# Joining the second head stage to the block of experts, moving two weight folds beside the first rotation, and four small moves

## The chip, the cores and the metric

The program runs on all 8 cores of one Trainium2 chip, two cores for each of 4 batch rows. The metric is the device time of the slowest core in microseconds. The engines are named PE (TensorE), ACT (ScalarE), DVE (VectorE), POOL (GpSimd) and SP (SyncE, which issues most transfers).

## What the kernel computes

Two transformer layers on `x` of shape (4, 512, 256): causal attention over the 512 positions of a batch row, with 16 heads (8 pairs) and low-rank (latent) queries and keys, multiplied in each layer by the silu of a feed-forward branch:

```python
x = L0_attn_x
xn = _layernorm(x, axis=-1)
s = _L0_attn_ref(xn, ...)
g = _silu(_L0_ffn_ref(xn, ...))
x = x + s * g
xn = _layernorm(x, axis=-1)
s = _L1_attn_ref(xn, ...)
g = _silu(_L1_ffn_ref(xn, ...))
x = x + s * g
```

`_L0_ffn_ref` is a mixture of 7 experts (top 2) and a shared one. `_L1_attn_ref` normalises its latents (root mean square, `c_q` of rank 192 and `c_kv` of rank 64), and has one rotated key shared by its heads. `_L1_ffn_ref` takes its weights from a table of 16 values by index.

## The kernel before

Each core computes layer 0 for all 512 positions of its batch row and layer 1 for its own 256 queries. Products are made of three matmuls of split operands, high by high, low by high and high by low (`matmul3`, L82 to L84). A program is a row of stages, each with its SBUF tensors, PSUM banks, semaphores and a block of five engine functions that run side by side. `Stage.__exit__` (L110) clears a stage's semaphores and puts a barrier of all engines behind it, unless the stage has `last=True`; the exit of a block is a barrier of its own (the rows with L113 and L116).

The stages in order are: `start` and head stage 0 (`heads` with layer 0, stage "hd0"), the experts (`experts`, stage "moe"), whose block ends in `between`, the head stage of layer 1 (`heads` with layer 1, stage "hd1"), and `finish` (stage "fi"), with the table's feed-forward part and the output.

A **fold** is the preparation of one pair's weights: PE multiplies two up projections to one matrix in the latent space (L392) and value by output weights (L397), ACT copies the high parts (L403, L405, L407) and DVE subtracts the low parts (L412, L415, L418). Layer 1 needs 8 folds. They stand in `between`, by turns in two pairs of PSUM banks, filling the waits of the norm: fold 4 and 5 around the sums of squares (L1514, L1517), 6 before and 7 after the transposes of the values (L492). DVE in `between` rotates the shared key (L1609, L1611), casts the mask, copies the core's own columns of `x` with `take(X)` (L1593, L1596), does fold 4, then CQ (L1619) and KV (L1622), the normalised latents, and the low part QL (L1626). POOL adds the rotated halves of the key (L1633, L1634).

In `heads`, the order of each engine's work is written by hand, pair by pair. For pair p, `queries(p)` on PE makes the latent queries and the rotated part (L82 to L84); ACT copies the first (L955, L956); `turns(p)` on DVE rotates the second (L1026 to L1035) and, in layer 0, POOL adds the halves (L1128). `scores(h, i)` (L875, L879), `maxes` (L1041), `exps` (L961), `turn` (the transposes, L896), `copy_turned` (L970, with L969 for the inverse sums) and `values` (L904) follow. In head stage 0, fold p + 2 of layer 0 runs inside the loop as well.

In `finish`, PE does six pieces of up and gate matmuls with `down(m - 2)` behind each, then `project` (24 matmuls by output half) twice and the last two `down`s:

```python
            project(nc, st, o_ps[0][:], 0).then_inc(s.attended, 1)
            down(IT - 2)
            project(nc, st, o_ps[1][:], 1).then_inc(s.attended, 1)
            down(IT - 1)
```

ACT applies silu (L1698), DVE multiplies both halves (L1717), then adds `own.X` to both (L1720), and SP stores each half (L1726).

## Time and profile before

| what | us |
|---|---|
| median of 3 runs | 395.29 (394.8 to 395.48) |
| the profiled execution | 399.42 |
| span of its slowest core (core 3) | 397.6 |
| spans of the others | 389.8 to 396.4 |
| start and first rotation (core 3) | 0 to 26.0 |
| head stage 0 | 26.0 to 158.3 |
| experts with `between` | 159.4 to 287.9 |
| head stage 1 | 289.9 to 371.6 |
| final stage | 372.4 to 397.6 |

The page lists busy time by engine (PE 345.2, DVE 281.2, ACT 224.0, POOL 177.2 us); a share over the span mixes stages with different limits, so a stage is read by itself: the windows give the busy time of each engine in a stretch and the granted clock of PE (1.00 is 2.4 GHz, 0.50 is 1.2 GHz). In a timeline a bracket tells how long the engine had been idle before an operation and what released it.

### The profile page before, as it was taken

Reading aid. Unit: us, or ns where it says so; the run is one execution under the profiler, and the core shown is the slowest. Engines: PE = TensorE matmul, PEld = TensorE weight load, DVE = VectorE, ACT = ScalarE, POOL = GpSimd, SP = SyncE. Lnnn points to the kernel's source line nnn. Section 1 sums busy time; section 2 is a strip of 40 time slices with the busy share of each in tenths; the row PEclk is TensorE's granted clock in tenths of the full one; section 3 lists DMA queues with packets and bytes.
Section 4 is the critical chain, followed back from the end, with each engine's and each line's share of the span. In section 5 each row is a group of like instructions: output and inputs, shape, how many; then the busy total and the mean of one; then the engine's idle time right before and its main releaser. Section 6 shows DMA issues by size and latency. Waiting matters only on the chain. (4 is left out here: it accounts for less than half of the span.)

```text
span 397.6 us, 5882 instructions; the slowest of 8 cores (389.8 to 397.6 us)
## 1 busy us (share of the span) xinstructions
PE 345.2 (87%) x1772; PEld 247.7 (62%) x1772; DVE 281.2 (71%) x603; ACT 224.0 (56%) x569; POOL 177.2 (45%) x192
## 2 busy tenths in 40 slices
PE   5778889987988966999996997989669999998795
PEld 4555556654655633776775875768455667764695
DVE  2878988989798682028979798569727788887131
ACT  3734585684665754348191826546524788888320
POOL 1086434877768831519797862002000245554000
PEclk9889999999899889899999888888567888888888
DMA  6521030230610210423635542234000001100000
GB/s 187 175 68 47 21 109 17 79 108 1 201 26 17 43 42 2 137 78 134 203 132 158 149 130 76 68 106 146 0 2 0 15 28 32 43 22 20 2 1 27
DMA packets 16983, 28.33 MB, mean 71 GB/s; under 512 B 3156, under 2 KB 9520, under 8 KB 16824
## 3 DMA queue, kind: packets, MB, share of 16 engines
q1 hardware_dynamic: 15080, 26.04, 21.7%
q10 hardware_dynamic: 1872, 1.92, 1.8%
q8 instruction: 14, 0.23, 0.2%
q14 instruction: 17, 0.14, 0.1%
HBM read 27.63 MB, written 0.32 MB: 70 GB/s over the span
## 5 line engine op out<-in xcount | busy, mean ns | idle before, releaser
L319 POOL TENSOR_SCALAR all_lut_leaf<-all_lut_bit,all_lut_steps,all_lut_table 128x288 f32<-128x288 int32 x96 | 60.2, 642 | 37.5 <-DVE all_lut_bits L310 34.7
L961 ACT ACTIVATE hd_probs<-hd_s_ps,hd_negmax 128x128 f32<-128x128 f32 (+2 forms) x96 | 51.6, 544 | 35.1 <-DVE hd_negmax L1041 34.2
L342 DVE COPY_PREDICATED all_lut_leaf<-all_lut_bits,all_lut_leaf 128x576 f32<-128x576 uint8 (+2 forms) x50 | 52.1, 1053 | 7.3 <-POOL all_lut_leaf L319 3.6
L1041 DVE TENSOR_REDUCE hd_negmax<-hd_s_ps 128x1 f32<-128x128 f32 (+2 forms) x96 | 44.6, 502 | 11.8 <-PE hd_s_ps L879 6.5
L896 PE MATMUL hd_t_ps<-all_identity,hd_probs 128*128 128x128 f32 x256 | 43.6, 297 | 9.9 <-ACT hd_probsT L970 9.6
L896 PEld LDWEIGHTS hd_t_ps<-all_identity,hd_probs 128*128 128x128 f32 x256 | 31.3, 151 | 26.4 <-issue 20.3
L970 ACT ACTIVATE hd_probsT<-hd_t_ps 128x128 f32<-128x128 f32 (+1 forms) x64 | 25.4, 431 | 24.1 <-PE hd_t_ps L896 24.1
L355 POOL TENSOR_TENSOR all_lut_weights_lo<-all_lut_leaf,all_lut_weights_hi 128x288 fp32r<-128x288 f32 x15 | 12.2, 815 | 46.3 <-ACT all_lut_weights_hi L347 46.3
L1132 POOL TENSOR_TENSOR head_outputs<-head_outputs_unsplit,head_outputs 128x512 fp32r<-128x512 f32 (+1 forms) x14 | 19.6, 1398 | 18.6 <-ACT head_outputs L976 18.3
L875 PE MATMUL hd_s_ps<-at0i_KE,hd_QE 128*128 128x128 f32 (+3 forms) x64 | 23.6, 479 | 3.1 <-POOL at0i_KO L1128 2.2
L875 PE MATMUL hd_s_ps<-at0i_KO,hd_QO 128*128 128x128 f32 (+3 forms) x64 | 23.0, 468 | 2.6 <-ACT hd_probs L961 2.6
L1384 DVE SCALAR_TENSOR_TENSOR moe_UL<-moe_up_ps,moe_b_up,moe_UH 128x512 fp32r<-128x512 f32 x16 | 11.2, 741 | 19.9 <-ACT moe_UH L1334 19.9
L904 PE MATMUL hd_o_ps<-hd_probsT,at0i_V 128*64 128x512 f32 (+3 forms) x128 | 20.6, 468 | 1.4 <-ACT hd_probsT L970 1.4
L1347 ACT ACTIVATE moe_GH<-moe_G 128x512 fp32r<-128x512 f32 x16 | 9.7, 632 | 18.5 <-DVE moe_G L1408 18.5
L961 ACT ACTIVATION_READ_ACCUMULATOR hd_probs<-hd_s_ps,hd_negmax 128x1 f32 x96 | 19.1, 199 | 0.0
L875 PE MATMUL hd_s_ps<-at_KE,hd_QE 128*128 128x256 f32 (+1 forms) x32 | 16.4, 599 | 2.6 <-DVE hd_QO L1035 2.3
L82 PE MATMUL moe_down_ps<-moe_GH,moe_hi_down 128*128 128x512 f32 x32 | 14.5, 452 | 4.5 <-DVE moe_GL L1413 4.5
L1240 POOL TENSOR_TENSOR moe_lo_up<-at_moe_raw_up,moe_hi_up 128x512 fp32r<-128x512 f32 x8 | 11.3, 1409 | 15.9 <-ACT moe_hi_up L1328 15.9
L904 PEld LDWEIGHTS hd_o_ps<-hd_probsT,at0i_V 128*64 128x64 f32 x128 | 9.0, 144 | 13.6 <-issue 10.7
L970 ACT ACTIVATE probsT<-hd_t_ps 128x256 f32<-128x256 f32 (+1 forms) x32 | 14.7, 482 | 4.7 <-PE hd_t_ps L896 4.4
L1408 DVE TENSOR_TENSOR moe_G<-moe_UP,all_gate 128x512 f32<-128x512 f32 x16 | 17.0, 1103 | 0.1
L1128 POOL TENSOR_TENSOR hd_QE<-all_gate,hd_RS 64x512 f32<-64x512 f32 x7 | 11.1, 1580 | 12.8 <-DVE hd_RS L1029 12.0
(305 smaller groups left out, 985.4 us busy)
## 6 DMA issues: line engine op xcount, KB each, us to landing
weights_to_fold<-in_fold SPq DMA_DIRECT2D x8, 640.0 KB, 5.1
at0i_stage_fold<-in_fold SPq DMA_DIRECT2D x8, 448.0 KB, 5.2
...
```

Source lines behind the costliest of these rows:

```text
L82: nc.tensor.matmul(out, w_hi, x_hi, start=first, stop=False)
L319: nc.gpsimd.tensor_scalar(g["leaf"][:, i, :], g["bit0"][:], g["steps"][:, i:i + 1], g["table"][:, 2 * i:2 * i + 1], ALU.mult, ALU.add).the ...
L342: nc.vector.copy_predicated(at[:, part, 0, :], mask, at[:, part, gap, :]).then_inc(lut.level_done, width // 2 if level == 1 else 1)
L355: nc.gpsimd.tensor_tensor(g["LL"][:, cols], g["leaf"][:, 0, :], plain(g["LH"][:, cols]), ALU.subtract).then_inc(lut.lo, 1)
L875: nc.tensor.matmul(out, q[:, p % 2, i * P:(i + 1) * P], kk[:, p % st.kbuf, 0:SEES[i] * P], start=True, stop=False)
L896: mm = nc.tensor.transpose(t_ps[i % 2][:, j * P:(j + 1) * P], PR[:, h % BACK, starts[i] + j, :], ident[:])
L904: mm = nc.tensor.matmul(o_ps[e * LAT:(e + 1) * LAT, FIRST[j] * P:NQ], st.V[:, j, :], PT[:, e, j, FIRST[j] * P:NQ], start=j == 0, stop=j == ...
L961: nc.scalar.activation(PR[:, h % BACK, starts[i]:starts[i + 1], :], score(h, i).rearrange("p (j n) -> p j n", j=SEES[i]), ACT.Exp, bias=NM ...
L970: nc.scalar.activation(PT[:, h % 2, 0:SEES[i], i * P:(i + 1) * P], t_ps[i % 2][:, 0:SEES[i] * P].rearrange("p (j n) -> p j n", j=SEES[i]), ...
L1041: nc.vector.tensor_reduce(NM[:, h % BACK, i:i + 1], score(h, i), AX.X, ALU.max, negate=True).then_inc(s.max_done, 1)
L1132: nc.gpsimd.tensor_tensor(st.outs.lo[:, p, :], scaled(p), plain(st.outs.hi[:, p, :]), ALU.subtract).then_inc(s.o_lo, 1)
L1408: V.tensor_tensor(G[:, m, :], UP[:, m, :], SG[:, m, :], ALU.mult).then_inc(s.glu_done, 1)
```

## The change

1. *The merge.* `heads` gives back its five engine functions. For layer 0 they run in a block of their own as before; for layer 1 they are called in the block of `experts`, behind those of `between`, with the PSUM banks of the experts and SBUF memory above theirs. The stage "hd1" is gone, and "moe" and "at0" have `last=True`. So between `between` and the queries of layer 1 no barrier and no clearing is left, and between head stage 1 and `finish` the block's exit alone. What the barrier ordered is now waited for by semaphore: q_lo and folds 0 to 4 before `queries(0)`, the keys and the mask before `scores(0, 0)`, folds 6 and 7 before their banks are written, V before `turn(0, 0)`.
2. *The folds.* Folds 6 and 7 of layer 1 move on PE from around the transposes to behind `queries(0)`; on ACT behind its copies of pair 0, on DVE behind `turns(0)`. Fold 6 has a third pair of banks. On ACT fold 5 moves behind QH, KE and KO, on DVE behind QL.
3. *Four small moves.* The first pair's key sums in head stage 0 go from POOL to DVE, and each of the first two heads' scores waits for its own half alone. ACT's part of a fold in head stage 0 goes from before the copies of the transposes to between their halves. `take(X)` goes from `between` to the start of DVE's part in `finish`. The second `project` goes behind the last `down`, and product, sum and store of the first output half run by themselves.

```diff
-        with Stage(nc, "at0") as outer:
+        with Stage(nc, "at0", last=True) as outer:
...
-            heads(nc, a, g, lut, None, 1, st)
...
+        attention = heads(nc, a, g, lut, None, 1, later, k.part("hd1"), Over(nc, "hd1", above).sb, banks=banks, folded=closing)
...
             closing.tensor(pe)
+            attention.tensor(pe)
...
+        s_ps, t_ps, pj_ps, o_ps = (banks[5], banks[6], banks[7]), banks[2:4], banks[0:2], banks[4][:, 0:NQ]
...
-                  spare_ps=banks[2:4], spare=(1, 3, 5, 7), ps=banks[0:2])
+                  (banks[0:2], banks[2:4], banks[6:8]), (0, 1, 0, 1, 0, 1, 2, 1))
...
         folds.tensor(nc, pe, 5, 5)
-        folds.tensor(nc, pe, 6, 6)
         pe.wait_ge(s.kv_ready, 1)
         turn_values(nc, pe, k, KV, g["ident"], v_ps).then_inc(s.v_ready, 1)
+
+    def tensor_latents(pe):
+        pe.wait_ge(s.q_lo, 1)
+        pe.wait_ge(folds.sem.wabs_copied, 5)
+        pe.wait_ge(folds.sem.wvo_copied, 5)
+
+    def tensor_late(pe):
+
+        pe.wait_ge(s.rms_logs_ready, 1)
+        folds.tensor(nc, pe, 6, 6)
         folds.tensor(nc, pe, 7, 7)
...
+            if i == 0 and layer == 0 and h < 2:
+                pe.wait_ge(s.qn_copied, 1)
+                pe.wait_ge(s.rp_done, h + 1)
+                pe.wait_ge(s.keys_done, h + 1)
+                pe.wait_ge(opened.latent_copied, h + 1)
...
         nc.vector.tensor_copy(g["own_mask_b"][:], own_mask)
-        take(g["X"], own.X, 1)
         folds.vector(nc, dve, 4, 4)
...
             project(nc, st, o_ps[0][:], 0).then_inc(s.attended, 1)
             down(IT - 2)
+            down(IT - 1)
             project(nc, st, o_ps[1][:], 1).then_inc(s.attended, 1)
-            down(IT - 1)
```

The orders below are excerpts; rows in between that are alike are left out at "...".

PE from the sums of squares on, before (`moe_up_ps` holds the folds, `moe_gate_ps` the values turned by L492, `hd_pj_ps` the queries):

```order
L1517 MATMUL moe_down_ps<-be_squares,all_ones 128x256 x2
L392 MATMUL moe_up_ps<-weights_to_fold_51 128x64 x4
L397 MATMUL moe_up_ps<-weights_to_fold_51 64x256 x2
L392 MATMUL moe_up_ps<-weights_to_fold_51 128x64 x4
L397 MATMUL moe_up_ps<-weights_to_fold_51 64x256 x2
L492 MATMUL moe_gate_ps<-all_identity,beside_folds 128x128 x4
L392 MATMUL moe_up_ps<-weights_to_fold_51 128x64 x4
L397 MATMUL moe_up_ps<-weights_to_fold_51 64x256 x2
L113 UNCONDITIONAL_BRANCH
L827 UNCONDITIONAL_BRANCH
L82 MATMUL hd_pj_ps<-at_latent_q_hi,at_w_latent_hi 128x256
```

and with the change (the queries now go to `moe_up_ps`, the scores to `moe_gate_ps`):

```order
L1557 MATMUL moe_down_ps<-be_squares,all_ones 128x256 x2
L397 MATMUL moe_up_ps<-weights_to_fold_51 128x64 x4
L402 MATMUL moe_up_ps<-weights_to_fold_51 64x256 x2
L497 MATMUL moe_gate_ps<-all_identity,beside_folds 128x128 x4
L82 MATMUL moe_up_ps<-at_latent_q_hi,at_w_latent_hi 128x256
...
L397 MATMUL moe_down_ps<-weights_to_fold_51 128x64 x4
L402 MATMUL moe_down_ps<-weights_to_fold_51 64x256 x2
L397 MATMUL moe_up_ps<-weights_to_fold_51 128x64 x4
L402 MATMUL moe_up_ps<-weights_to_fold_51 64x256 x2
L890 MATMUL moe_gate_ps<-at_KE,hd_QE 128x256
```

The two branches are gone, and folds 6 and 7 stand between the 12 query matmuls and the first scores.

DVE from the cast of the mask on, before (`be_CQ` is CQ, `beside_folds` in L1622 is KV, `at_latent_q_lo` is QL):

```order
L1612 CAST all_own_mask_bf<-loaded_ahead 128x512
L1593 COPY at_own_x<-all_x 128x2x128 x2
L1596 COPY_PREDICATED at_own_x<-loaded_ahead,all_x 128x2x128 x2
L412 TENSOR_TENSOR at_w_latent_lo<-moe_up_ps,at_w_latent_hi 128x256
L415 TENSOR_TENSOR at_folded<-moe_up_ps,at_folded 128x256
L418 TENSOR_TENSOR at_plain_lo<-weights_to_fold_51,at_plain_hi 128x256
L1619 SCALAR_TENSOR_TENSOR be_CQ<-be_CQ,be_qnorm,be_rms_rstd 128x256 x2
L1622 SCALAR_TENSOR_TENSOR beside_folds<-beside_folds,loaded_ahead,be_rms_rstd 128x512
L412 TENSOR_TENSOR at_w_latent_lo<-moe_up_ps,at_w_latent_hi 128x256
...
L1626 TENSOR_TENSOR at_latent_q_lo<-be_CQ,at_latent_q_hi 128x512
```

and with the change:

```order
L1676 CAST all_own_mask_bf<-loaded_ahead 128x512
L417 TENSOR_TENSOR at_w_latent_lo<-moe_up_ps,at_w_latent_hi 128x256
...
L1682 SCALAR_TENSOR_TENSOR be_CQ<-be_CQ,be_qnorm,be_rms_rstd 128x256 x2
L1685 SCALAR_TENSOR_TENSOR beside_folds<-beside_folds,loaded_ahead,be_rms_rstd 128x512
L1688 TENSOR_TENSOR at_latent_q_lo<-be_CQ,at_latent_q_hi 128x512
L417 TENSOR_TENSOR at_w_latent_lo<-moe_up_ps,at_w_latent_hi 128x256
...
L1049 TENSOR_TENSOR hd_RS<-moe_up_ps,loaded_ahead 128x256
L1050 TENSOR_TENSOR all_gate<-moe_up_ps,loaded_ahead 128x256
```

The copies are gone from here, QL stands ahead of fold 5, and the rotation (L1049) follows fold 5 directly.

ACT in head stage 0 at one of the six places where a fold stands among the copies, before:

```order
L403 ACTIVATE at0i_w_latent_hi<-hd_fold_ps 128x128
L405 ACTIVATE folded_50<-hd_fold_ps 128x256
L407 ACTIVATE at0i_plain_hi<-at0i_stage_plain 128x384
L969 ACTIVATE head_outputs_unsplit<-hd_t_ps 8x128
L970 ACTIVATE hd_probsT<-hd_t_ps 128x128
L970 ACTIVATE hd_probsT<-hd_t_ps 128x2x128
L970 ACTIVATE hd_probsT<-hd_t_ps 128x3x128
```

and with the change:

```order
L988 ACTIVATE head_outputs_unsplit<-hd_t_ps 8x128
L989 ACTIVATE hd_probsT<-hd_t_ps 128x128
L989 ACTIVATE hd_probsT<-hd_t_ps 128x2x128
L408 ACTIVATE at0i_w_latent_hi<-hd_fold_ps 128x128
L410 ACTIVATE folded_50<-hd_fold_ps 128x256
L412 ACTIVATE at0i_plain_hi<-at0i_stage_plain 128x384
L989 ACTIVATE hd_probsT<-hd_t_ps 128x3x128
```

The fold's three copies moved behind the copies of the first half of the transposes.

## Rows read from the trace of the kernel before

**Rows 1.** Windows by stage, core 3: instructions counted behind each x.

```profile
core 3: us, PE busy (x) PEld busy (x) DVE busy (x) ACT busy (x) POOL busy (x), PEclk, DMA share, GB/s
...
281.00:290.00 9.00, 5.82 (x26) 4.03 (x25) 4.57 (x11) 4.42 (x10) 0.00 (x0) 0.50 0.00 0
290.00:300.00 10.00, 7.72 (x31) 6.04 (x32) 4.09 (x13) 2.08 (x6) 0.00 (x0) 0.61 0.01 2
...
327.00:345.00 18.00, 18.00 (x107) 12.48 (x106) 15.62 (x43) 15.36 (x43) 9.91 (x12) 0.81 0.12 33
```

**Rows 2.** Timeline of the stage between: start, us, engine, line, operation, [idle before].

```profile
267.93 0.49 DVE L1593 COPY at_own_normed<-all_gate 128x256 f32<-128x256 f32 x2
...
275.89 1.56 DVE L1593 COPY at_own_x<-all_x 128x256 f32<-128x256 f32 x2
...
276.45 1.18 PE L392 MATMUL moe_up_ps<-weights_to_fold 128*128 128x64 f32 x8
...
277.16 1.42 POOL L1634 TENSOR_TENSOR at_KO<-beside_folds 64x512 f32<-64x512 f32 x1
277.17 0.84 ACT L1558 ACTIVATE be_rms_rstd<-be_rms_rstd 128x768 f32<-128x768 f32 x1
...
280.12 0.87 DVE L1619 SCALAR_TENSOR_TENSOR be_CQ<-be_CQ,be_qnorm,be_rms_rstd 128x256 f32<-128x256 f32 x2
280.92 0.74 DVE L1622 SCALAR_TENSOR_TENSOR beside_folds<-beside_folds,loaded_ahead,be_rms_rstd 128x512 f32<-128x512 f32 x1
...
282.58 0.68 DVE L1626 TENSOR_TENSOR at_latent_q_lo<-be_CQ,at_latent_q_hi 128x512 fp32r<-128x512 f32 x1
...
282.94 1.12 PE L492 MATMUL moe_gate_ps<-all_identity,beside_folds 128*128 128x128 f32 x4
...
283.84 1.81 PE L392 MATMUL moe_up_ps<-weights_to_fold 128*128 128x64 f32 x8
...
285.58 1.12 PE L397 MATMUL moe_up_ps<-weights_to_fold 128*64 128x256 f32 x4
...
287.51 0.41 DVE L418 TENSOR_TENSOR at_plain_lo<-weights_to_fold,at_plain_hi 128x256 fp32r<-128x256 f32 x1
```

**Rows 3.** Timeline of head stage 1, its first queries and scores.

```profile
289.89 0.55 PE L82 MATMUL hd_pj_ps<-at_latent_q_hi,at_w_latent_hi 128*128 128x256 f32 x1 [3.18 <-PEq L116]
...
295.07 0.79 PE L875 MATMUL hd_s_ps<-at_KE,hd_QE 128*128 128x256 f32 x2 [2.28 <-DVE hd_QO L1035]
...
295.72 0.40 PE L82 MATMUL hd_pj_ps<-at_latent_q_hi,at_w_latent_hi 128*128 128x256 f32 x1
```

**Rows 4.** Timeline, from head stage 1 to the final stage.

```profile
371.14 0.42 DVE L1066 TENSOR_TENSOR head_outputs<-hd_o_ps,head_outputs 128x256 fp32r<-128x256 f32 x1 [3.56 <-ACT head_outputs L979]
...
372.42 0.39 PE L82 MATMUL fi_gu_ps<-at_own_normed_hi,all_lut_weights_hi 128*128 128x256 f32 x1 [1.74 <-PEq L116]
```

**Rows 5.** Timeline, the end of the final stage.

```profile
393.06 0.66 ACT L1698 ACTIVATE at_own_gate<-fi_d_ps 128x256 f32<-128x256 f32 x2 [7.09 <-PE fi_d_ps L84]
393.89 0.75 DVE L1717 TENSOR_TENSOR at_own_gate<-at_own_gate,fi_o_ps 128x256 f32<-128x256 f32 x2 [7.48 <-ACT at_own_gate L1698]
394.56 0.76 DVE L1720 TENSOR_TENSOR at_own_gate<-at_own_gate,at_own_x 128x256 f32<-128x256 f32 x2
```

**Rows 6.** Timeline, the first pair's key sums and maximum in head stage 0.

```profile
22.96 1.26 POOL L1128 TENSOR_TENSOR at0i_KE<-st_rotated,hd_RS 64x512 f32<-64x512 f32 x1
...
24.29 1.46 POOL L1128 TENSOR_TENSOR at0i_KO<-st_rotated,hd_RS 64x512 f32<-64x512 f32 x1
...
27.22 0.62 DVE L1041 TENSOR_REDUCE hd_negmax<-hd_s_ps 128x1 f32<-128x128 f32 x2 [0.58 <-PE hd_s_ps L877]
```

**Rows 7.** Timeline at one fold in head stage 0, then line 403: who waited (us, times).

```profile
98.13 0.25 ACT L969 ACTIVATE head_outputs_unsplit<-hd_t_ps 8x128 f32<-8x128 f32 x1
98.28 0.52 ACT L970 ACTIVATE hd_probsT<-hd_t_ps 128x128 f32<-128x128 f32 x2
...
98.68 1.73 PE L896 MATMUL hd_t_ps<-all_identity,hd_probs 128*128 128x128 f32 x7 [1.40 <-ACT hd_probsT L970]
...
  DVE at0i_w_latent_lo L412: 3.0, 5
```

More of the change, by code:

```diff
@@ L195, in build @@
             outer.sb("kept", [P, (kept.end - beneath) // WORD])
-            st = later
-            heads(nc, a, g, lut, None, 1, st)
-            finish(nc, g, lut, st, own, stored, out.rearrange("(c p) t -> p c t", p=P))
+            finish(nc, g, lut, later, own, stored, out.rearrange("(c p) t -> p c t", p=P))
 KINDS = ("up", "gate", "down")
@@ L366, in __init__ @@
         self.width = sum(PLAIN[layer].values())
-        self.ps, self.spare_ps, self.spare = ps or [k.ps(f"fold_ps{i}", [P, SEQ]) for i in range(2)], spare_ps, spare
+        self.sets, self.home = sets, home
         self.sem = k.named("wabs_ready wabs_hi wabs_copied wvo_ready wvo_hi wvo_copied plain_hi_done plain_lo_done")
@@ L381, in tensor @@
         self.staged(pe, "fold", p)
-        before = max([m + 1 for m in range(n) if (m in self.spare) == (n in self.spare)], default=0)
+        before = max([m + 1 for m in range(n) if self.home[m] == self.home[n]], default=0)
         wait(pe, self.sem.wabs_copied, before)
@@ new lines, in heads @@
+    QE, QO = sb("QE", [P, 2, NQ]), sb("QO", [P, 2, NQ])
+    RS = sb("RS", [P, 2, SEQ])
+    starts = [sum(SEES[:i]) for i in range(TILES + 1)]
+    shared_from = -(-nc.sbuf_base // 32) * 32
+    PR = sb("probs", [P, BACK, starts[-1], P])
+    if layer == 0:
+        PT = k.sb("probsT", [P, 2, QT, NQ])
+    else:
+        PT = g["PT1"][:].rearrange("p (e j n) -> p e j n", e=2, j=QT)
+    NM, SM = (sb(n, [P, BACK, TILES]) for n in ("negmax", "sums"))
+    RC = sb("inv_sums", [P, 2, 2, TILES])
+    unsplit = halves(g[f"UNSPLIT{layer}"], NQ)
@@ new lines, in heads, with scratch @@
+    s = k.named("qn_ready qn_copied rp_ready rp_read rp_turned rp_done keys_done s_ready max_done exp_done inv_done norm_done "
+                "t_ready t_copied o_ready o_copied o_hi o_lo inv_turned inv_stored")
+    spread = [k.sem(f"inv_spread{i}") for i in range(2)]
+    if layer == 0:
+        router = Router(k, moe)
+        folds = Folds(k, 0, st, lambda p: g["fold"][:, p % 2], lambda p: g["plain"][:, p % 2],
+                      lambda eng, kind, p: eng.wait_ge(staged[kind, p % 2], 16 * (p // 2 + 1)),
+                      (pj_ps, (o_ps, s_ps[0])), (0, 1) + (0,) * (PAIRS - 2))
+        taken = [shared_from]
+        def scratch(name, shape, dt=F32):
+            cols, at = int(np.prod(shape[1:])), taken[0]
+            taken[0] += cols * WORD
+            t = nc.alloc_sbuf_tensor_at(f"st_{name}", [P, cols], dt, offset=at)
+            return t if len(shape) == 2 else t[:].rearrange("p (c n) -> p c n", c=shape[1]) if len(shape) == 3 else \
+                t[:].rearrange("p (b c n) -> p b c n", b=shape[1], c=shape[2])
+        opening = start(nc, a, g, lut, staged, moe, st, k, scratch, (*s_ps, *t_ps, o_ps), folds)
+        opened, norm = st.sem, st.norm
+        first_rotated = scratch("rotated", [P, 2, SEQ])
+        assert taken[0] <= shared_from + (BACK * starts[-1] * P + 2 * QT * NQ) * WORD
+    else:
+        folds = folded.folds
@@ new lines, in heads, with sync, stage, spread_inverses @@
+    attention = Buffers()
+    def sync(sp):
+        def stage(p):
+            sp.wait_ge(folds.sem.wvo_ready, p - 1)
+            stage_fold(sp, a, g, staged, p)
+            sp.wait_ge(folds.sem.plain_lo_done, p - 1)
+            stage_plain(sp, a, g, staged, p)
+        def spread_inverses(p):
+            sp.wait_ge(s.inv_turned, p + 1)
+            sp.dma_start(inv_dram[p], RT).then_inc(s.inv_stored, 16)
+            sp.wait_ge(s.inv_stored, 16 * (p + 1))
+            for e in range(2):
+                sp.dma_start(spread_to(p)[e * LAT:(e + 1) * LAT, :],
+                             inv_dram[p, e * TILES:(e + 1) * TILES].rearrange("i q -> (i q)").unsqueeze(0).to_broadcast([LAT, NQ])).then_inc(spread[p % 2], 16)
+        if layer == 0:
+            opening.sync(sp)
+            stage(2)
+            stage(3)
+        for p in range(PAIRS - 1):
+            if layer == 0 and p + 4 < PAIRS:
+                stage(p + 4)
+            if layer == 0 and p == 4:
+                for e in range(2):
+                    for n in KINDS:
+                        load_expert(sp, a, moe, n, e)
+            spread_inverses(p)
@@ L1169, in experts @@
     SPREAD = 4
-    with Stage(nc, "moe") as k:
+    with Stage(nc, "moe", last=True) as k:
         raw, loaded = moe.raw, moe.loaded
@@ L1233, in _ @@
             closing.sync(sp)
+            attention.sync(sp)
         @block.gpsimd
```

771 lines of the change are left out of this document (382 added, 389 removed).

## The prediction

> **What bounds the kernel now.** The profiled execution took 399.42 us, its slowest core spans 397.6 us; that is 1% over the median of the runs, 395.29. The terms below are differences in microseconds and are taken off the median unscaled. I read the windows by stage first [rows 1]: where the heads run, PE is the bound (18.00 busy of 18.00 in 327 to 345). In the two windows around the junction it is not: 5.82 of 9 busy in 281 to 290 and 7.72 of 10 in 290 to 300, at a granted clock of 0.50 and 0.61. So I read the timeline there. What is to be seen in it [rows 2] is a chain over DVE: the Exp of the norm ends at 278.01 (277.17 + 0.84), but its product CQ starts only at 280.12, since the copies of `take(X)` and fold 4 stand ahead of it in DVE's queue. KV and QL follow. PE does the value transposes at 282.94 and fold 7 at 283.84, whose low part ends DVE's work at 287.92. Then come the barriers: PE's first query matmul starts at 289.89 [rows 3], 1.97 us later; its idle time is put down to L116, the barrier at a stage's end. The 12 matmuls of `queries(0)` end at 292.79, and PE waits 2.28 us for the rotation on DVE; `queries(1)` starts at 295.72. The other places are short: the border to the final stage [rows 4], the tail after the last down matmul [rows 5], the first softmax [rows 6] and the fold's place among ScalarE's copies in head stage 0 [rows 7].
>
> **The junction (merge, folds 6 and 7 moved, `take(X)` out of the way).** I follow the new order from the Exp's end, which nothing in the change moves. Fold 4's three DVE subtractions take the place of the copies, from 275.9, and are done before 278. CQ then starts at 278.1 instead of 280.12. CQ, KV and QL cost 0.87 + 0.74 + 0.68 [rows 2]; ScalarE's QH runs beside KV, so KV ends at 279.8 and QL at 280.6 with the steps between. PE transposes from 279.9 to 281.0 (1.12), and `queries(0)` follows at once, since q_lo and the folds up to 4 are done and no barrier stands between: 281.05 plus 2.9 us (289.89 to 292.79) is 283.95. Now folds 6 and 7 stand on PE: 1.81 + 1.12, less their overlap, is 2.86 each, so 5.7 and 289.7. The rotation (2.28) ends at 286.2 beside them and no longer holds PE. The first scores run at 289.7, `queries(1)` at 290.35 rather than 295.72: **5.4 us** if the clock stays at 0.50. Those waiting behind: DVE has the lows of folds 6 and 7 ahead of the first maximum and ends them about 291, when the scores are there; ScalarE's fold copies stand ahead of the first exponential likewise. Both are about as late after the scores as before.
>
> At the level of 0.81 the same chain costs less: a fold's first half took 1.18 at 276.45 against 1.81 at 283.84, so a fold is about 1.9, the queries 2.9 x 0.50 / 0.81 = 1.8, and `queries(1)` starts at about 286.6: **9.1 us**. These are the two bounds. PE works without a gap from 279.9 on in the new order; in the old, a first stretch at the higher level came at about 295.7, 5.8 us after the queries began (0.61 is the mean of 290 to 300, between 0.50 and 0.81). If it comes back as late, some of folds 6 and 7 runs at it. I take **6.2**, nearer to the lower bound, because 281 to 290 was all at 0.50 though PE was busy for 5.82 of it.
>
> One thing speaks against the moved fold 4: the two copies of `take(X)` took 1.56 us beside the sums on POOL, and the like pair 0.49 where POOL was idle [rows 2]. Fold 4 and the start of CQ now stand beside these sums (the second ends at 278.58); fold 4 has 2 us of room, CQ has none. The Trainium skill, SBUF — State Buffer, "SBUF: two separate sides", makes it stricter: of a VectorE operation with two SBUF inputs and a GpSimd one that reads SBUF, the later waits for the whole of the earlier. By that CQ would start near 278.6, and the sum below would be 8.5 instead of 9.0. The copies' rows show a stretching and not who waited; I keep 278.1, and 0.5 in the range.
>
> **Border to the final stage.** From the last DVE operation (371.14 + 0.42 = 371.56) to PE's 372.42 [rows 4] it is 0.86 us with a block's exit, a clearing of semaphores and a barrier; the last two go. The junction with two such pairs took 1.97, so a pair is worth up to 1.11 and this border at most 0.86; an exit and a branch remain. I take **0.6**, from 0.2 to 0.86.
>
> **Tail.** Now the last down matmul is followed by two silus (0.66), two products (0.75), two sums (0.76) [rows 5], and by the second store. After the change the 24 matmuls of the second projection stand last; silu, the first half's product, sum and store lie beside them. Left behind the last matmul: one product and one sum, 0.41 each like other DVE operations on 256 columns [rows 2], then the same store. PE's last matmul ends about where the first silu starts now, 393.06; the last sum then ends at about 393.95 rather than 395.32 (394.56 + 0.76): **1.4**, from 1.0 to 1.7. `take(X)` lands at the head of this stage on DVE, which there is idle until the first silu; its plain half costs 0.49 there, as beside an idle POOL [rows 2], and is hidden, and the predicated half is no longer than what the old place shows; without that cover it would shift the first product by as much.
>
> **First softmax.** The two key sums run on POOL from 22.96 to 25.75; DVE's first maximum is at 27.22 [rows 6]. On DVE a sum of 512 columns costs twice the 0.41 of one of 256 columns [rows 2], so both end at about 22.96 + 1.65 = 24.6, 1.1 earlier, and POOL is idle meanwhile, so that what stands behind them in DVE's queue runs without its company. That queue is then the limit: it is 1.65 longer by the sums and shorter by what POOL's sums stretched. I take **0.8** for the maximum, from 0 to 1.3.
>
> **Fold order in head stage 0.** The inverse sums' copy and the first two copies, 0.25 + 0.52 = 0.77 us [rows 7], now come ahead of the fold's three ScalarE operations, in 6 pairs. For: PE waited 1.40 us for such a copy. Against: DVE waited for the fold's first operation 5 times, 3.0 us in all, and each of these becomes about 0.77 longer. A pair gains or loses 0.8 at most and mostly one pays for the other: **0**, from -2.5 to +2.5.
>
> Sum: 6.2 + 0.6 + 1.4 + 0.8 + 0 = 9.0. **395.29 - 9.0 = 386.3 us**.
>
> **Rivals.**
> *The clock comes back at the junction.* PE at 0.81 from the queries on: 9.1 in place of 6.2, 383.4 us. For it: PE has work without a gap there. Against it: 290 to 300 was at 0.61 with 7.72 of 10 busy. The Trainium skill, TensorE: Matmul & The Clock Gate, "Part 1: The HAM clock gate", says that the low clock is the default and that activity releases it; by that rule this rival is what a denser PE would bring. The windows show both levels, but none shows how soon a PE busy from end to end comes back here. Chance 0.17.
> *Head stage 0 pays for the fold's place.* The five waits of DVE grow by 0.77 each, 3.9 us, and PE gains nothing because its transposes then wait for DVE's chain: 9.0 - 3.9 = 5.1, 390.2 us. Chance 0.14.
> *The first pair is not what sets the pace*, or the merge doesn't do what it says: a later wait in head stage 1 (the exchange of inverse sums, the table chunks) swallows the junction's gain, and border, tail and start remain: 2.8, 392.5 us. Against it: PE is full in 327 to 345 and nothing but PE's own work delays it. Chance 0.08.
> *Slower: the clock stays low into the pairs.* The change takes away the 2 us pause and puts folds, whose matmuls are short, into the first rotation. If PE then holds 0.50 into the dense pairs, two pairs of 18.0 us at 0.81 [rows 1] cost 18.0 x 0.81 / 0.50 = 29.2, so 5.6 each. From the second such pair on (11.2 against 9.0) the kernel is slower: 397.5 us. Against it: before, the same dense work raised the clock within the first pair. Chance 0.04.
>
> **How the numbers follow.** The forecast has 0.57, its own range (5.0 to 7.5 at the junction, the bounds of the small terms partly cancelling) is 384.0 to 388.6. To hold 8 in 10 the range takes in most of the returned clock and of a loss in head stage 0: 381.8 to 390.8. What a measurement here can tell from no change is 0.2%, 0.8 us. Faster by more: all but the last rival and a sliver of the one before, 0.93; within it 0.03; slower 0.04.
>
> **What would show it.** Junction: CQ at 278 (as measured from the Exp's end), no idle time of PE put down to L116, queries directly behind the transposes, the first scores directly behind fold 7 with no wait for DVE; the clock of that window says which of the two bounds holds. Final stage: one product and one sum behind the last matmul. Head stage 0: the first maximum near 26.4, and the sum of PE's waits for copies against DVE's waits for the fold. I am wrong if PE still waits for DVE behind the folds, if the clock in the pairs after 300 is below before's 0.81, or if head stage 0 is longer by more than 2.5 us.

## The result and the profile after

The changed kernel takes 381.55 us (median of 4 runs, 381.01 to 382.74) against 395.38 for the kernel before; the ratio is 0.9653, 95% interval 0.9625 to 0.9681, a gain of 13.8 us where 9.0 were forecast, 0.25 us beyond the low end of the range. Ratios here and below leave disturbed executions out on both sides.

Below stand the windows of the changed kernel's slowest core (core 6, span 379.4 us), which answer to [rows 1]:

```profile
core 6: us, PE busy (x) PEld busy (x) DVE busy (x) ACT busy (x) POOL busy (x), PEclk, DMA share, GB/s
...
277.00:281.00 4.00, 3.89 (x21) 3.68 (x20) 2.11 (x6) 2.94 (x8) 0.00 (x0) 0.57 0.02 4
281.00:290.00 9.00, 7.40 (x45) 4.76 (x44) 7.31 (x22) 4.70 (x14) 0.00 (x0) 1.00 0.00 1
290.00:300.00 10.00, 9.73 (x69) 7.37 (x69) 6.90 (x25) 7.74 (x21) 2.31 (x4) 1.00 0.04 9
...
327.00:345.00 18.00, 14.81 (x100) 9.71 (x98) 15.32 (x39) 15.41 (x44) 8.81 (x13) 1.00 0.10 26
```

The clock is at its low level for a short stretch behind 277 alone; 281 to 290, at 0.50 before, is at 1.00. This core runs the pairs at 1.00 too; of the execution shown before, cores 2 and 3 had 0.81 there and the six others 1.00. To compare cores at the same level, here is core 0, which had no 0.81 in either; first before:

```profile
280.00:288.00 8.00, 5.30 (x24) 3.49 (x23) 4.93 (x12) 4.31 (x10) 0.00 (x0) 0.51 0.00 0
288.00:298.00 10.00, 7.20 (x29) 6.27 (x30) 2.80 (x9) 2.08 (x6) 0.00 (x0) 0.54 0.01 2
```

and after:

```profile
275.00:279.00 4.00, 3.97 (x20) 3.93 (x20) 2.26 (x7) 2.51 (x7) 0.00 (x0) 0.57 0.00 0
279.00:288.00 9.00, 7.36 (x43) 4.78 (x43) 7.00 (x19) 4.89 (x15) 0.00 (x0) 1.00 0.00 1
```

The trace's record of the granted clock gives the length: before, the six cores without 0.81 were at 0.50 for 17.1 us each at the junction; after, all eight for 3.4 us.

The timeline of the changed kernel at the junction (core 6), to be read beside [rows 2, 3]:

```profile
274.75 1.24 DVE L1682 SCALAR_TENSOR_TENSOR be_CQ<-be_CQ,be_qnorm,be_rms_rstd 128x256 f32<-128x256 f32 x2 [0.57 <-ACT be_rms_rstd L1620]
275.92 0.74 DVE L1685 SCALAR_TENSOR_TENSOR beside_folds<-beside_folds,loaded_ahead,be_rms_rstd 128x512 f32<-128x512 f32 x1
...
276.69 0.69 DVE L1688 TENSOR_TENSOR at_latent_q_lo<-be_CQ,at_latent_q_hi 128x512 fp32r<-128x512 f32 x1
276.71 0.66 PE L497 MATMUL moe_gate_ps<-all_identity,beside_folds 128*128 128x128 f32 x4 [2.06 <-DVE beside_folds L1685]
...
277.48 0.55 PE L82 MATMUL moe_up_ps<-at_latent_q_hi,at_w_latent_hi 128*128 128x256 f32 x1
...
280.18 1.34 PE L397 MATMUL moe_down_ps<-weights_to_fold 128*128 128x64 f32 x8
...
282.03 1.10 PE L397 MATMUL moe_up_ps<-weights_to_fold 128*128 128x64 f32 x8
...
283.64 0.70 PE L890 MATMUL moe_gate_ps<-at_KE,hd_QE 128*128 128x256 f32 x2
...
284.21 0.37 PE L82 MATMUL moe_up_ps<-at_latent_q_hi,at_w_latent_hi 128*128 128x256 f32 x1
```

CQ now waits for the Exp alone. PE waits once, 2.06 us for KV, and from there has no wait until the scores: transposes, queries, folds 6 and 7, scores follow each other as the new order has them. The queries still run at the low level, fold 7 at the high one: on the eight cores the clock is back 3.3 to 3.8 us after the queries begin, against 8.0 to 8.7 on the six cores of the kernel before that had no 0.81.

The border to the final stage and its end, answering to [rows 4, 5]:

```profile
356.44 0.42 DVE L1095 TENSOR_TENSOR head_outputs<-moe_gate_ps,head_outputs 128x256 fp32r<-128x256 f32 x1 [3.05 <-ACT head_outputs L998]
...
357.17 0.36 PE L82 MATMUL fi_gu_ps<-at_own_normed_hi,all_lut_weights_hi 128*128 128x256 f32 x1 [1.19 <-PEq L113]
...
376.37 0.42 DVE L1791 TENSOR_TENSOR at_own_gate<-at_own_gate,fi_o_ps 128x256 f32<-128x256 f32 x1 [1.67 <-PE fi_o_ps L84]
376.83 0.43 DVE L1794 TENSOR_TENSOR at_own_gate<-at_own_gate,at_own_x 128x256 f32<-128x256 f32 x1
377.28 0.37 SPq L1800 DMA_DIRECT2D outT<-at_own_gate  x1
```

From DVE's end at 356.86 to PE's start it is 0.31 us instead of 0.86, and one product and one sum are left behind the last matmul. The start, answering to [rows 6]:

```profile
22.64 1.30 DVE L1057 TENSOR_TENSOR at0i_KE<-st_rotated,hd_RS 64x512 f32<-64x512 f32 x1
...
23.97 0.68 DVE L1057 TENSOR_TENSOR at0i_KO<-st_rotated,hd_RS 64x512 f32<-64x512 f32 x1
...
25.25 0.79 PE L890 MATMUL hd_s_ps<-at0i_KE,hd_QE 128*128 128x128 f32 x2 [1.56 <-DVE folded L420]
...
27.32 0.62 DVE L1070 TENSOR_REDUCE hd_negmax<-hd_s_ps 128x1 f32<-128x128 f32 x2 [0.72 <-PE hd_s_ps L892]
```

The first key sum on DVE took 1.30 us beside POOL's sum and the second 0.68; PE then waits for fold 1's low part, which stands behind them on DVE.

Since the slowest core is another one from run to run, the stages are compared by the median of all eight cores of one profiled execution: the difference of the starts (or ends) of the same instructions on each core, taken from the records. "start" is the time to the first exponential, counted from 0.13 us behind the span's start; "head 0" from there to the last DVE sum of head stage 0; "experts" to the end of the norm's Exp; "CQ" to CQ's start; "scores" on to the first scores of head stage 1; "head 1" to its last DVE sum; "border" to the first silu; "final" to the last matmul; "tail" to the end of the last store's issue. The time of a run is that of its slowest core, so a difference of medians need not come out of it to the tenth.

| run | ratio (95%) | start | head 0 | experts | CQ | scores | head 1 | border | final | tail |
|---|---|---|---|---|---|---|---|---|---|---|
| before | 1 | 29.02 | 128.29 | 117.45 | 2.55 | 14.34 | 74.72 | 2.55 | 17.28 | 2.83 |
| changed | 0.9653 (0.9625 to 0.9681) | 27.83 | 127.37 | 116.89 | 0.14 | 8.90 | 73.23 | 2.00 | 17.48 | 1.31 |
| a1_after | 0.9657 (0.9626 to 0.9687) | 27.40 | 127.34 | 117.52 | 0.14 | 9.11 | 73.23 | 2.00 | 17.51 | 1.31 |
| e1_folds_ahead | 0.9775 (0.9754 to 0.9796) | 27.18 | 127.19 | 117.18 | 0.14 | 11.65 | 73.83 | 2.00 | 17.48 | 1.31 |
| e2_two_blocks | 0.9746 (0.9725 to 0.9767) | 27.11 | 127.41 | 117.35 | 0.14 | 12.26 | 73.23 | 2.00 | 17.51 | 1.31 |
| e3_keys_pool | 0.9642 (0.9608 to 0.9676) | 27.79 | 127.05 | 117.48 | 0.14 | 9.06 | 73.23 | 2.00 | 17.49 | 1.31 |
| e4_act_fold_first | 0.9683 (0.9643 to 0.9724) | 27.86 | 127.63 | 117.51 | 0.14 | 8.91 | 73.24 | 2.00 | 17.49 | 1.31 |
| e5_take_between | 0.9770 (0.9738 to 0.9802) | 27.32 | 127.45 | 117.45 | 2.80 | 10.80 | 74.88 | 2.00 | 17.51 | 1.31 |
| e6_finish_order | 0.9640 (0.9605 to 0.9675) | 27.68 | 127.37 | 117.43 | 0.14 | 9.24 | 73.23 | 2.00 | 17.28 | 2.55 |
| e7_fold_in_gap | 0.9634 (0.9612 to 0.9656) | 27.33 | 127.16 | 117.45 | 0.14 | 7.17 | 74.38 | 2.62 | 17.56 | 1.31 |
| e10_start_as_before | 0.9689 (0.9664 to 0.9714) | 29.32 | 126.82 | 116.81 | 0.14 | 8.89 | 73.22 | 2.00 | 17.50 | 1.31 |
| e11_gap_warm_tail | 0.9602 (0.9574 to 0.9630) | 27.96 | 127.30 | 117.50 | 0.14 | 7.16 | 73.19 | 2.00 | 17.49 | 1.31 |
| e12_take_warm | 0.9681 (0.9646 to 0.9716) | 27.65 | 127.12 | 116.88 | 2.30 | 7.24 | 73.38 | 2.00 | 17.50 | 1.31 |
| e13_gap_pool_warm | 0.9613 (0.9568 to 0.9659) | 28.21 | 127.42 | 117.13 | 0.14 | 7.15 | 73.18 | 2.00 | 17.50 | 1.31 |

The gain by these medians: 7.9 us from the Exp to the first scores (2.55 + 14.34 against 0.14 + 8.90), 1.5 in head stage 1, 1.2 at the start, 0.9 in head stage 0, 0.6 before the Exp, 0.55 at the border and 1.3 behind it (1.52 in the tail less 0.2 in the final stage); 13.9 together.

### The profile page after: what moved, and what is told of

Same layout as the page of the kernel before. It is cut to its first block and busy times, and to the rows that moved or that the text cites. A ratio compares the mean times of both kernels' runs of the same rounds, so it can differ in the third digit from the quotient of the medians.

```text
span 379.4 us, 5851 instructions; the slowest of 8 cores (376.3 to 379.4 us)
## 1 busy us (share of the span) xinstructions
PE 323.1 (85%) x1772; PEld 230.9 (61%) x1772; DVE 277.7 (73%) x605; ACT 222.2 (59%) x569; POOL 171.9 (45%) x190
## 5 line engine op out<-in xcount | busy, mean ns | idle before, releaser
L980 ACT ACTIVATE hd_probs<-hd_s_ps,hd_negmax 128x128 f32<-128x128 f32 (+1 forms) x64 | 33.1, 525 | 29.7 <-DVE hd_negmax L1070 29.3
L1070 DVE TENSOR_REDUCE hd_negmax<-hd_s_ps 128x1 f32<-128x128 f32 (+1 forms) x64 | 27.2, 478 | 4.6 <-PE hd_s_ps L892 4.4
L914 PE MATMUL hd_t_ps<-all_identity,hd_probs 128*128 128x128 f32 x160 | 24.3, 283 | 5.9 <-ACT hd_probsT L989 5.9
L914 PEld LDWEIGHTS hd_t_ps<-all_identity,hd_probs 128*128 128x128 f32 x160 | 18.0, 145 | 14.1 <-ACT hd_probs L980 8.2
L1164 POOL TENSOR_TENSOR head_outputs<-head_outputs_unsplit,head_outputs 128x512 fp32r<-128x512 f32 (+1 forms) x14 | 17.2, 1228 | 18.4 <-ACT head_outputs L995 18.0
L82 PE MATMUL moe_down_ps<-moe_GH,moe_hi_down 128*128 128x512 f32 x32 | 13.8, 430 | 6.1 <-DVE moe_GL L1452 6.1
L352 ACT ACTIVATE all_lut_weights_hi<-all_lut_leaf 128x288 fp32r<-128x288 f32 x15 | 6.7, 444 | 18.0 <-DVE all_lut_leaf L347 18.0
L914 PE MATMUL moe_up_ps<-all_identity,hd_probs 128*128 128x128 f32 x96 | 16.0, 277 | 1.1 <-DVE hd_probs L1086 1.1
L1160 POOL TENSOR_TENSOR hd_QE<-all_gate,hd_RS 64x512 f32<-64x512 f32 x7 | 10.7, 1525 | 11.3 <-DVE hd_RS L1052 10.2
L989 ACT ACTIVATE probsT<-moe_up_ps 128x256 f32<-128x256 f32 (+1 forms) x32 | 14.5, 480 | 2.0 <-PE moe_up_ps L914 1.4
```

What stands on the lines that cost most here:

```text
L82: nc.tensor.matmul(out, w_hi, x_hi, start=first, stop=False)
L914: mm = nc.tensor.transpose(t_ps[i % 2][:, j * P:(j + 1) * P], PR[:, h % BACK, starts[i] + j, :], ident[:])
L980: nc.scalar.activation(PR[:, h % BACK, starts[i]:starts[i + 1], :], score(h, i).rearrange("p (j n) -> p j n", j=SEES[i]), ACT.Exp, bias=NM ...
L989: nc.scalar.activation(PT[:, h % 2, 0:SEES[i], i * P:(i + 1) * P], t_ps[i % 2][:, 0:SEES[i] * P].rearrange("p (j n) -> p j n", j=SEES[i]), ...
L1070: nc.vector.tensor_reduce(NM[:, h % BACK, i:i + 1], score(h, i), AX.X, ALU.max, negate=True).then_inc(s.max_done, 1)
L1164: nc.gpsimd.tensor_tensor(st.outs.lo[:, p, :], scaled(p), plain(st.outs.hi[:, p, :]), ALU.subtract).then_inc(s.o_lo, 1)
```

## The experiments

All are edits of the changed kernel, and each was timed against the kernel before on the same chip.

**a1_after.** The changed kernel again, no edit.

> The changed kernel again, as the mark for the three others of this group: 381.5 us, ratio to before 0.965. By the trace of the changed kernel the low clock at the junction lasts 3.4 us on every core; if this run shows 3.4 us again on most cores, the short low stretch belongs to the kernel and not to one execution.

The ratio came back at 0.9657, every stage within 0.7 us of the first execution's, and 73.23 in head stage 1 to the digit.

**e1_folds_ahead.** The merge without the moved folds (ACT's and DVE's parts move with them):

```diff
...
         folds.tensor(nc, pe, 5, 5)
+        pe.wait_ge(s.rms_logs_ready, 1)
+        folds.tensor(nc, pe, 6, 6)
         pe.wait_ge(s.kv_ready, 1)
         turn_values(nc, pe, k, KV, g["ident"], v_ps).then_inc(s.v_ready, 1)
+        folds.tensor(nc, pe, 7, 7)
...
```

> The merge alone: folds 6 and 7 go back ahead of the queries on PE, ACT and DVE (6 before the value transposes, 7 behind them), in the merged block. Theory A (the gain at the junction is PE without a long pause, and with it the clock back after 3.4 us instead of 17.1): DVE's lows of folds 6 and 7 stand before the rotation again, so the first scores come about 1 us later than in the changed kernel (10.0 us after the norm's Exp instead of 8.9) and PE pauses 3 to 4 us before them: 382.5 to 384 us, and more if that pause makes the clock fall. Rival (the place of the folds is the whole gain): the junction is back near before's 14.3 us behind CQ, 386 us or more.

The first scores came 2.8 us later (11.65 against 8.90) and head stage 1 took 0.6 more; the ratio is 0.9775, which is 386.7 us on the 395.61 of the kernel before in this group. So it cost more than theory A's 382.5 to 384, as A allows if the clock falls in the pause: seven cores had two low stretches of 3.4 us, 3.4 us apart, instead of one, the eighth one of 10.2. The place of the folds is worth some 3 to 5 us (3.4 by the stages, 4.8 by the ratio). The time is within the rival's 386 or more, but the junction is not near its 14.3: the merge with the folds ahead keeps more than half of the gain, so the rival, by which the place is all of it, falls.

**e2_two_blocks.** The border of a block is back:

```diff
-        block = k.stack.enter_context(nc.Block())
+        first = ExitStack()
+        block = first.enter_context(nc.Block())
...
-            attention.tensor(pe)
...
+        first.close()
+        block = k.stack.enter_context(nc.Block())
+        block.tensor(attention.tensor)
...
```

> The changed kernel with one block border put back between the stage between and head stage 1: a block's exit, with no clearing and no second barrier; the folds stay behind the queries. Theory A: PE stands still until ScalarE and VectorE have done fold 5, some 3 us more than its wait for KV; the low stretch grows from 3.4 us to 6.8 or more, so the cost is the pause plus 1 to 3 us of queries and folds at 1.2 GHz: 384 to 386 us. Rival B (the clock adds nothing, a barrier costs what it lasts): the first scores come later by the pause alone, about 2 us, 383.5 us, with the low stretch still at 3.4.

First scores 3.4 us later, ratio 0.9746, 385.6 us: theory A's 384 to 386. The low stretch was 6.8 us on seven cores and 13.7 on one, so rival B's unchanged 3.4 falls. Most of the delay is the pause itself: by the medians the queries start 6.0 us behind the Exp's end instead of 2.9, and from there to the scores it takes 6.5 instead of 6.2. In the windows of core 0 the clock stays low over the queries and into fold 6, until 281.3:

```profile
274.00:281.00 7.00, 4.28 (x20) 3.90 (x21) 2.42 (x7) 3.48 (x9) 0.00 (x0) 0.53 0.00 1
```

**e5_take_between.** `take(X)` back ahead of fold 4, and out of the final stage:

```diff
         nc.vector.tensor_copy(g["own_mask_b"][:], own_mask).then_inc(s.mask_cast, 1)
+        take(g["X"], own.X, 1)
         folds.vector(nc, dve, 4, 4)
...
```

> The changed kernel with take(X) back in the stage between, ahead of fold 4 and CQ on DVE. Theory A: CQ starts some 2.5 us after the Exp instead of 0.14, PE's pause before the value transposes grows from 2.1 to some 4.5 us and the low stretch from 3.4 to 6.8 or more: 384 to 386. Rival (only the delay counts): 383.8. Rival (PE's folds cover it): 381.5.

CQ came 2.66 us later (2.80 against 0.14), but the first scores 4.6 later and head stage 1 took 1.65 more: 6.2 us for a delay of 2.7. All eight cores were low for 13.7 us. The ratio is 0.9770, 386.4 us, 4.6 us over the changed kernel in the time of the slowest core; both rivals fall.

Undone one at a time, the moved folds, the missing border and the moved `take(X)` cost 4.8, 3.7 and 4.6 us by the ratio. That is more than what junction and head stage 1 gained together, so these are not shares that add up; each undoing brings back a pause of PE and more of the low clock.

**e12_take_warm.** The same, with the pause of PE filled:

```diff
         folds.tensor(nc, pe, 5, 5)
+        pe.wait_ge(s.rms_logs_ready, 1)
+        for _ in range(20):
+            nc.tensor.matmul(banks[7][:, 0:P], g["ident"][:], g["ones"][:], start=True, stop=True)
         pe.wait_ge(s.kv_ready, 1)
...
```

> The run with take(X) back in the stage between (386.65 us, low stretch 13.7 us on every core) plus 20 matmuls of no use on PE, into a free bank, in the pause before the value transposes: they put no result anywhere and leave nothing out. Theory A (the pause costs twice, once as a delay of 2.66 us and once as the low clock behind it): the delay stays, the low stretch falls to 3.4 us or none, and the time comes back to 383 to 384.5. Rival (the delay and the later order cost it all, the low clock is a companion): 386 or more.

Most of the delay stayed (CQ at 2.30) and the low stretch at the junction was gone on all eight cores. From CQ to the first scores it took 7.24 instead of 10.80, and head stage 1 73.38 instead of 74.88. The ratio is 0.9681, 382.5 us, against 0.9770 without the 20 matmuls, and the intervals lie apart: useless work on PE gave back 3.5 us. The price of the clock stands in one pair of numbers: from the first query matmul to the first scores PE does the same work without a wait in both runs, in 8.44 us at 0.50 and in 4.65 at 1.00 (6.17 in the changed kernel, where the clock rises on the way). PE's pause in e5_take_between, on core 0, then the windows of this core, first e5_take_between, then e12_take_warm:

```profile
277.40 1.11 PE L497 MATMUL moe_gate_ps<-all_identity,beside_folds 128*128 128x128 f32 x4 [3.85 <-DVE beside_folds L1686]
```

```profile
276.00:280.00 4.00, 2.60 (x12) 2.58 (x13) 2.93 (x7) 3.18 (x8) 0.00 (x0) 0.56 0.00 0
280.00:290.00 10.00, 10.00 (x44) 7.89 (x43) 4.91 (x14) 3.48 (x11) 0.00 (x0) 0.50 0.00 1
```

```profile
276.00:280.00 4.00, 3.96 (x36) 3.76 (x34) 2.92 (x8) 3.04 (x7) 0.00 (x0) 1.00 0.00 0
280.00:290.00 10.00, 8.36 (x52) 5.62 (x52) 8.23 (x25) 6.00 (x18) 0.00 (x0) 1.00 0.00 1
```

In the first PE is busy for all of 280 to 290 and the clock stays at 0.50; in the second it does more instructions (52 against 44) in less time. The second window of the first pair is the one to remember: busy time alone doesn't tell that an engine runs at half speed. Nor is work without a wait enough to bring the clock back soon: here it came back 12.8 us after the transposes began, in the changed kernel 4.3 after (core 0), with the same order of work on PE behind a pause of 2.06 instead of 3.85 us. The sum of the pauses does not give the length either: e2_two_blocks had two, of 2.55 us each on core 0, and was low for 6.8. What sets it was not isolated.

**e7_fold_in_gap.** PE's part of fold 6 into its wait for KV:

```diff
         folds.tensor(nc, pe, 5, 5)
+        pe.wait_ge(s.rms_logs_ready, 1)
+        folds.tensor(nc, pe, 6, 6)
         pe.wait_ge(s.kv_ready, 1)
...
     def tensor_late(pe):
-        pe.wait_ge(s.rms_logs_ready, 1)
-        folds.tensor(nc, pe, 6, 6)
         folds.tensor(nc, pe, 7, 7)
```

> The changed kernel with PE's part of fold 6 moved from behind the queries into PE's 2.06 us pause before the value transposes; ACT's and DVE's parts stay. Theory A: no pause, no low stretch (or a shorter one), and fold 6's 1.6 to 1.9 us leave PE's chain; the rotation on DVE becomes the limit, first scores about 7.2 us after the Exp instead of 8.9: 379.5 to 380 us. Rival: the rotation or ScalarE's fold copies set the first scores and softmax already, 381.5 us.

At the junction it did what theory A said: first scores at 7.17 us behind CQ instead of 8.90, and no low stretch there on any core, though PE still waits 0.45 us or 0.95 for KV. But head stage 1 took 74.38 instead of 73.23 and the border 2.62 instead of 2.00, and the ratio, 0.9634, is not apart from the changed kernel's. On seven cores the clock fell near 350, in the last pair's waits, where the changed kernel's doesn't fall; on the eighth, which kept it, head stage 1 took 73.27.

**e11_gap_warm_tail.** The same with 18 small matmuls of no use in those waits:

```diff
+WARM = ((0, 8), (4, 6))
...
+        def warm(n):
+            if layer == 1:
+                for _ in range(n):
+                    nc.tensor.matmul(s_ps[1][:, 0:P], ident_b[:], g["mask_b"][:], start=True, stop=True)
         for h in (HEADS - 2, HEADS - 1):
             for i in range(TILES):
                 turn(h, i)
+                warm(WARM[h - HEADS + 2][i] if layer == 1 else 0)
...
```

> Fold 6 in PE's pause, as in the earlier run of it, plus 18 small bf16 matmuls of no use in the waits of the last pair of head stage 1. That earlier run had its first scores 1.8 us earlier but lost 1.0 to 1.2 us in head stage 1 on the seven cores whose clock fell near 350, and up to 1.2 at the border behind it. Theory A: with PE busy in the last pair's waits the clock does not fall, head stage 1 takes 73.3 us again and the border 2.0: 379.7 us. Rival (head stage 1 is longer because the earlier start only moves the wait to ScalarE or VectorE): 74.4 us stay without a low stretch, 381.5.

Head stage 1 took 73.19 and the border 2.00 again, and the gain at the junction stayed, so the rival falls by the stages. The ratio is 0.9602, 379.4 us, the lowest of this study; its interval overlaps those of e7_fold_in_gap and, barely, of the changed kernel, so the time alone doesn't settle the last step. The windows of core 0 of e7_fold_in_gap and then of this run show the fall and its absence:

```profile
348.00:350.00 2.00, 1.31 (x9) 0.82 (x10) 0.00 (x0) 0.90 (x2) 0.73 (x1) 0.78 0.00 0
350.00:354.00 4.00, 2.82 (x18) 2.35 (x15) 1.71 (x5) 1.67 (x2) 0.00 (x0) 0.50 0.00 0
```

```profile
348.00:350.00 2.00, 1.65 (x20) 1.30 (x18) 1.33 (x4) 1.89 (x6) 1.35 (x2) 1.00 0.29 58
350.00:354.00 4.00, 2.51 (x26) 1.80 (x26) 0.83 (x3) 1.44 (x4) 0.73 (x1) 1.00 0.00 0
```

**e13_gap_pool_warm.** That kernel with POOL's sums held back:

```diff
         pool.wait_ge(s.turned, 1)
+        pool.wait_ge(s.kv_ready, 1)
         nc.gpsimd.tensor_tensor(st.KE[LAT:P, 0, :], RM[LAT:P, :], RS[LAT:P, :], ALU.add).then_inc(s.keys_added, 1)
```

> The kernel of the run beside it, with POOL's two sums of the shared key held back until KV is done, so that CQ and the low part of fold 4 on VectorE run without company (CQ took 1.24 us beside a sum on POOL, 0.87 for the pair before). If CQ's stretching sits on the chain, the first scores come 0.4 us earlier: 379.3. Rival: the sums then collide with QL and the rotation, and nothing is gained or 0.4 lost: 379.7 to 380.1.

The first scores did not move (7.15 against 7.16). In the timeline of core 0 CQ is back at 0.88, and fold 5's last subtraction now takes 1.02 beside the sums:

```profile
272.62 0.88 DVE L1689 SCALAR_TENSOR_TENSOR be_CQ<-be_CQ,be_qnorm,be_rms_rstd 128x256 f32<-128x256 f32 x2 [0.49 <-ACT be_rms_rstd L1627]
...
276.65 1.02 DVE L424 TENSOR_TENSOR at_plain_lo<-weights_to_fold,at_plain_hi 128x256 fp32r<-128x256 f32 x1
```

So the company of POOL costs CQ 0.37 us, and where it is moved to, it costs 0.6 (the like subtraction of fold 4, without company, took 0.42). The medians show both: the queries start 2.51 us behind the Exp's end instead of 3.12 in e11_gap_warm_tail, and from there to the first scores it takes 4.78 instead of 4.18.

**e3_keys_pool.** The first pair's key sums back on POOL:

```diff
...
-                if r == 1:
-                    continue
...
-.then_inc(s.rp_done, 1)
+.then_inc(s.keys_done if r == 1 else s.rp_done, 1)
```

> The changed kernel with the first pair's key sums back on POOL (each head's scores still wait for their own half alone). If the key sums are what made the first softmax earlier (27.3 to 28.1 us on most cores against 28.2 to 30.9 before), it comes 0.8 to 1.5 us later and the time is 382.3 to 383. Rival: the earlier start is how the first loads landed in that execution, 381.5.

The start was 27.79, the ratio 0.9642: no loss, and the start lies between the 27.40 and 27.83 of the changed kernel's two executions. No gain or loss by the engine of the sums is to be seen.

**e10_start_as_before.** That kernel with the first two heads' scores waiting for both halves:

```diff
-                pe.wait_ge(s.rp_done, h + 1)
-                pe.wait_ge(s.keys_done, h + 1)
-                pe.wait_ge(opened.latent_copied, h + 1)
+                pe.wait_ge(s.rp_done, 2)
+                pe.wait_ge(s.keys_done, 2)
+                pe.wait_ge(opened.latent_copied, 2)
```

> The changed kernel with the start of head stage 0 as before: the key sums on POOL and the first two heads' scores waiting for both halves. The run with the sums alone on POOL showed no loss. If the waits by half are what shortened the start, the first softmax comes 1 to 1.5 us later than the changed kernel's 27.8 (28.8 to 29.3) and the time is 382.5 to 383; if the start is earlier for another reason (how the first loads land), it stays at 27.3 to 27.9 and 381.6 us.

The first exponential came at 29.32, as before the change; the waits by half are what made it earlier, 1.5 us. Head stage 0 was then 0.5 us shorter (126.82 against 127.37), so by the stages about 1 us carries to the end; the ratio, 0.9689 (382.8 us), has the same sign, with intervals that overlap.

**e4_act_fold_first.** The fold's ScalarE part back ahead of the copies:

```diff
-            if h >= 2:
-                for i in range(TILES // 2):
-                    copy_turned(h - 2, i)
             if e == 1 and layer == 0 and p + 2 < PAIRS:
                 fold(p + 2)
             if h >= 2:
-                for i in range(TILES // 2, TILES):
+                for i in range(TILES):
                     copy_turned(h - 2, i)
```

> The changed kernel with ScalarE's part of a fold in head stage 0 back ahead of the copies of the transposes. Forecast of the prediction: no difference, 381.5. Rival 1: the copies' place is what shortened head stage 0 behind its first softmax from a mean of 128.2 to 127.4 us, 382.3. Rival 2: DVE's waits for the fold grew by it, and this undo is faster, 380.8 or less.

Head stage 0 took 127.63 us (a mean over the cores of 128.20, against 127.42 in the changed kernel) and the ratio is 0.9683; the intervals overlap. The sign is rival 1's, the size is 0.3 to 0.8 us, and this run alone doesn't settle it. What the order does is plain in the waits, first the kernel before, then the changed one (engine, line, waited for: us, times, longest):

```profile
PE hd_t_ps L896 <- ACT hd_probsT L970: 9.6, 10, 2.4
...
DVE at0i_w_latent_lo L412 <- ACT at0i_w_latent_hi L403: 3.0, 5, 0.9
```

```profile
PE hd_t_ps L914 <- ACT hd_probsT L989: 5.9, 9, 2.5
...
DVE at0i_w_latent_lo L417 <- ACT at0i_w_latent_hi L408: 5.1, 5, 1.5
```

PE waits 3.7 us less for the copies and DVE 2.1 more for the fold. With the order back, in head stage 0 of e4_act_fold_first, PE waits 9.4 to 9.6 us and DVE 2.6 on cores 0, 4 and 6; in the changed kernel the same cores show 4.8 to 5.9 and 4.8. That the order moves the waits is shown; what it is worth in time is not.

**e6_finish_order.** The final stage's order back:

```diff
-            down(IT - 1)
             project(nc, st, o_ps[1][:], 1).then_inc(s.attended, 1)
+            down(IT - 1)
...
+            for m in range(DC):
```

> The changed kernel with the final stage's order back: the second projection ahead of the last down matmuls, products, sums and stores by both halves at the end. The tail behind the last matmul is again 2.8 us instead of 1.3: 383.0. Rival (the final store's time covers it): 381.5.

The tail was 2.55 and the matmuls' part 17.28 instead of 17.48: by the stages the new order is worth 1.0 us, and the span's last instruction, too, comes 4.40 us behind the last matmul instead of 3.06. The ratio, 0.9640, doesn't show it; it is a quarter of a per cent, within the interval. The time is the rival's 381.5, so it can't rule out that part of the gain is lost again behind the records.

## Why the prediction was wrong, point by point

**The junction's order was right, its clock was not.** CQ directly behind the Exp, no idle time at a barrier, queries behind the transposes, scores behind fold 7 without a wait for DVE: all of it stands in the timeline. The step that failed is the size of the junction's term, "I take 6.2, nearer to the lower bound, because 281 to 290 was all at 0.50 though PE was busy for 5.82 of it". Measured: 7.9 us to the first scores, and 8.3 to the start of `queries(1)`, the landmark of the forecast (17.89 us behind the Exp's end before, 9.61 after, medians). Two of its readings don't carry over. It assumed a return as late as 5.8 us behind the start of the queries, and nothing in the rows supported that for the new order: the clock came back 3.3 to 3.8 us behind it, so fold 7 and all that follows ran at 1.00. And its higher level, 0.81, from which the upper bound of 9.1 comes, was that of two cores of one execution; the others had 1.00.

The rival "the clock comes back at the junction" (9.1 there, 383.4 us, chance 0.17) is nearer to what happened, though the clock came back behind the queries and not, as it says, from the queries on. The rule of the Trainium skill, TensorE: Matmul & The Clock Gate, "Part 1: The HAM clock gate", that the low clock is the default and activity releases it, was cited for that rival. The trace agrees in part: the clock was low for 17.1 us before, 3.4 us after and not at all with the pause filled in e12_take_warm, but in e5_take_between it stayed low while PE worked without a wait for 12.8 us. So the price of the low clock is shown, and that PE's pauses bring it on; why it lasted 3.4 us in the changed kernel and not longer stays open.

**A term was missing.** The upper bound of 9.1 ended at `queries(1)`. But before, the clock was low until 294 to 297 on the six cores at 1.00, behind the first scores, and head stage 1 got 1.5 us shorter (74.72 to 73.23) by having it back; with the low stretch of e5_take_between it is 1.65 longer again, and without it, in e12_take_warm, 1.5 of that is gone. The forecast put this at nothing. Junction and this together are 9.4 where 6.2 were forecast, and that is most of the miss: 13.9 by the stages against 9.0.

**Start: 0.8 was taken for the wrong reason.** 1.2 was measured, so the size was near by luck. No gain of the key sums' engine is to be seen (e3_keys_pool), and a sum of 512 columns took 1.30 beside POOL and 0.68 alone, not twice 0.41. The waits by half, which the prediction had no term for, are worth 1.5 at the first exponential and, by the stages, about 1 at the end (e10_start_as_before). The forecast that DVE's own queue is the limit then held: PE waits for fold 1's low part.

**Fold order: 0 was forecast, with 2.5 either way.** Both waits moved as told, PE's down and DVE's up. The net is a gain of 0.3 to 0.8 by e4_act_fold_first, not settled by its time. Of the 0.9 us by which head stage 0 got shorter some part therefore stays without a proven cause; the same holds for 0.6 ahead of the Exp, since a1_after, the same kernel, shows 117.52 there like the kernel before.

**Border and tail held.** 0.55 for the border against 0.6, and 1.3 for the final stage against 1.4 (1.5 in the tail, 0.2 lost in the matmuls ahead of it).

**CQ beside POOL** took 1.24 us instead of 0.87. The strict form of the rule of the Trainium skill, SBUF — State Buffer, "SBUF: two separate sides", would have started CQ behind POOL's sum; the record has CQ starting 0.14 us behind the Exp, while that sum ran, and lasting 0.37 longer. By the records, then, the start did not wait; whether the operation waited inside its 1.24 us or ran slower they don't tell. The cost is within the 0.5 that the prediction left for it in its range.

The other rivals fell: head stage 0 didn't pay (127.37 against 128.29), the junction's gain was not swallowed later (head stage 1 got shorter), and the clock in the pairs was not below before's.
